# Silu of the convolved channels as one ScalarE function, and another order of the steps in the steady turns of a recurrent mixer

## The edit

Silu of the convolved channels becomes one ScalarE function, in place, near the end of ScalarE's list; VectorE's two steps and the halving of the taps go. In `iteration` the lists of the engines are put in another order; the last turns' own lists stay.

```diff
-                ch(dve.tensor_scalar(taps[:, :, :], taps[:, :, :], 0.5, None, ALU.mult))
...
 GpSimd, iteration:
+                    if z:
+                        clear_x(r, 0)
                     if a:
                         query_decay(p, 0)
-                        query_decay(p, 1)
                     if d:
                         gate_power(done, 0)
                         gate_scale(done, 0)
-                    if z:
-                        clear_x(r, 0)
                     if a:
+                        query_decay(p, 1)
                         query_decay(p, 2)
                         query_decay(p, 3)
+                        query_decay(p, 4)
+                    if z:
+                        clear_x(r, 1)
                     if d:
                         gate_power(done, 1)
                         gate_scale(done, 1)
-                    if z:
-                        clear_x(r, 1)
                     if a:
-                        query_decay(p, 4)
                         query_decay(p, 5)
...
 VectorE:
-                def silu(r, half):
...
-                    dve.scalar_tensor_tensor(y, th, 1.0, y, ALU.add, ALU.mult).then_inc(yy_r, 1)
...
                     if z:
                         eliminate(r, 10, 14)
+                        eliminate(r, 14, 23)
+                        eliminate(r, 23, 24)
                     if a:
-                        weights(p, 1)
+                        query_mask(p, 1)
+                        weights(p, 2)
+                        weights(p, 3)
+                    if z:
+                        eliminate(r, 24, 29)
+                    if d:
+                        residual(done, 0)
+                    if z:
+                        eliminate(r, 29, 31)
+                        turn_inverse(r)
+                    if a:
+                        query_mask(p, 2)
                     if d:
                         gate_mean(done, 1)
                     if z:
-                        eliminate(r, 14, 23)
...
                         gate_silu(r, 0)
                     if a:
+                        weights(p, 4)
                     if z:
+                        gate_silu(r, 1)
                     if a:
                         weights(p, 5)
                     if z:
+                        gate_silu(r, 2)
+                        gate_silu(r, 3)
                     if a:
                         query_mask(p, 3)
+                        weights(p, 6)
+                    if d:
+                        residual(done, 1)
+                    if a:
+                        weights(p, 7)
                     if proj:
                         conv(nxt, 0, 1)
...
                         gated(r, 0)
-                    if proj:
-                        silu(nxt, 0)
-                    if z:
                         gated(r, 1)
-                    if proj:
-                        silu(nxt, 1)
...
 ScalarE:
-                def tanh(r, half):
-                    y = yv[r.par] if half else yqk
+                def silu(r, half):
+                    y = (yv[r.par] if half else yqk)[:, :, :, :].rearrange("p c s t -> p (c s) t")
                     act.wait_ge(conv_r, r.n * 48 + 24 * half + 24)
-                    act.activation(raw[:, 8 * half:8 * half + 8, :, TAPS - 1:].rearrange("p c s t -> p (c s) t"),
-                                   y[:, :, :, :].rearrange("p c s t -> p (c s) t"), ACT.Tanh).then_inc(th_r, 1)
+                    act.activation(y, y, ACT.Silu).then_inc(yy_r, 1)
...
-                    if proj:
-                        tanh(nxt, 0)
-                    if z:
+                        rhs_read(r, 1, 3)
                         x_read(r, 1, 1)
-                        rhs_read(r, 1, 3)
                         x_read(r, 1, 2)
                     if proj:
-                        tanh(nxt, 1)
+                        silu(nxt, 0)
                     if z:
                         x_read(r, 1, 3)
                     if proj:
+                        silu(nxt, 1)
                         decay_terms(nxt, 1)
...
 TensorE, iteration:
                     if z:
                         gate_product(r, 1, proj)
...
                         gate_product(r, 2, proj)
+                        gate_product(r, 3, proj)
+                        value(r, 0, a)
+                    if d:
+                        output_turn(done, 1)
                     if a:
                         products(p, 3)
                     if d:
-                        output_turn(done, 1)
...
                         output_product(done, 1)
                     if z:
-                        value(r, 0, a)
+                        value(r, 1, a)
                         join(r, 0, a)
                         join(r, 1, a)
-                        value(r, 1, a)
-                        join(r, 2, a)
                         value(r, 2, a)
                         value(r, 3, a)
+                        join(r, 2, a)
                         join(r, 3, a)
                         inverse(r, 0)
                         inverse(r, 1)
+                        inverse(r, 2)
...
                         substitute(r, 1, 1)
+                        substitute(r, 1, 2)
                         outputs(r, 0)
-                        substitute(r, 1, 2)
+                        substitute(r, 1, 3)
                         outputs(r, 1)
-                        substitute(r, 1, 3)
                         outputs(r, 2)
                         outputs(r, 3)
```

More of the change, by code:

```diff
@@ L1202, in delta_net @@
         ps = ctx.enter_context(nc.psum_tensor("d_ps", [128, 8, 512], F32))
-        (wz_in, wo_in, wz_r, d_init, xT_in, xz_in, nd_zero, nd_out, ue_in, ud_out, ut_in, qkv_mm, raw_r, tap_r, conv_r, th_r, yy_r,
+        (wz_in, wo_in, wz_r, d_init, xT_in, xz_in, nd_zero, nd_out, ue_in, ud_out, ut_in, qkv_mm, raw_r, tap_r, conv_r, yy_r,
          kq_mm, qm_r, gl_r, dec_mm, e_r, nt_r, qd_r, sel_r, elim_r, z_mm, thz_r, sz_r, vt_mm, p_mm, rc_r, t_mm, xc_r,
@@ L1208, in delta_net @@
                 "wz_in", "wo_in", "wz_ready", "init", "xT_in", "xz_in", "blocks_zeroed", "blocks_out", "blocks_in", "inverse_out", "inverse_in",
-                "qkv_mm", "raw_ready", "tap_ready", "conv_steps", "th_ready", "silu_ready", "kq_mm", "qmasked_ready",
+                "qkv_mm", "raw_ready", "tap_ready", "conv_steps", "silu_ready", "kq_mm", "qmasked_ready",
                 "gl_ready", "dec_mm", "decay_ready", "nt_ready", "qd_ready", "blocks_masked", "inverse_ready", "z_mm",
@@ L1647, in conv @@
                         dve.scalar_tensor_tensor(y, raw[:, t, :, k:k + S], taps[:, t, k:k + 1], y, ALU.mult, ALU.add).then_inc(conv_r, 1)
-                def silu(r, half):
-                    y = yv[r.par] if half else yqk
-                    y = y[:, :, :, :].rearrange("p c s t -> p (c s) t")
-                    th = raw[:, 8 * half:8 * half + 8, :, TAPS - 1:].rearrange("p c s t -> p (c s) t")
-                    dve.wait_ge(th_r, r.n * 2 + half + 1)
-                    dve.scalar_tensor_tensor(y, th, 1.0, y, ALU.add, ALU.mult).then_inc(yy_r, 1)
                 def gated(r, m):
@@ L1666, in iteration @@
                     if a:
-                        query_mask(p, 0)
+                        weights(p, 0)
                     if z:
                         eliminate(r, 9, 10)
-                    if a:
-                        weights(p, 0)
                     if d:
                         gate_mean(done, 0)
+                    if a:
+                        query_mask(p, 0)
+                        weights(p, 1)
                     if z:
                         eliminate(r, 10, 14)
+                        eliminate(r, 14, 23)
+                        eliminate(r, 23, 24)
                     if a:
-                        weights(p, 1)
+                        query_mask(p, 1)
[10 more added lines that the diff above has]
+                        query_mask(p, 2)
                     if d:
@@ L1680, in iteration @@
                     if z:
-                        eliminate(r, 14, 23)
-                    if a:
-                        query_mask(p, 1)
-                    if z:
-                        eliminate(r, 23, 24)
                         gate_silu(r, 0)
                     if a:
[L1688 to L1691, removed]
+                        weights(p, 4)
                     if z:
-                        eliminate(r, 24, 29)
+                        gate_silu(r, 1)
                     if a:
-                        weights(p, 4)
-                        query_mask(p, 2)
                         weights(p, 5)
                     if z:
-                        eliminate(r, 29, 31)
-                        turn_inverse(r)
-                        gate_silu(r, 1)
+                        gate_silu(r, 2)
+                        gate_silu(r, 3)
                     if a:
                         query_mask(p, 3)
+                        weights(p, 6)
+                    if d:
```

(108 more changed lines are left out.)

## The program it belongs to

```python
mixed = hidden @ W_qkv.T                                  # 2048 channels
y = causal_depthwise_conv(mixed, conv_w)                  # 4 taps
q, k, v = split(jax.nn.silu(y))                           # 8, 8 and 16 heads of 64
z = (hidden @ W_z.T)
beta, g = jax.nn.sigmoid(hidden @ W_b.T), -jnp.exp(A_log) * softplus(hidden @ W_a.T + dt_bias)
def step(S, t):
    S = S * exp(g[t])
    S = S + k[t] (v[t] - k[t] S) * beta[t]
    return S, q[t] S                                      # o[t]
h = o * jax.nn.silu(z)
out = (h * rsqrt(mean(h * h) + 1e-6) * norm_weight) @ W_out.T
```

## The kernel as it stood

| what | value |
|---|---|
| median of three runs | 2748.21 us |
| the profiled execution, and its span | 2751.68 us, 2750.0 us |
| busy over the span: PE, PEld, DVE, ACT, POOL | 86%, 66%, 72%, 47%, 31% |
| mean granted TensorE clock | 0.924 of full speed |
| DVE silu step of half the channels, twice a turn (L1654) | 2.05 us |
| ACT Tanh of half the channels, twice a turn (L2031) | 1.73 us |
| DVE, first gated step (L1660) of two turns running | 1181.33 and 1255.34 us |

### Its profile

How to read it: one execution, slowest core, us unless ns; L and a number is a source line. 1 busy time by engine, 2 the same in 40 slices (tenths; PEclk the granted TensorE clock), 3 DMA queues, 4 the chain that set the end, 5 groups by cost and what they waited for, 6 DMA issues and landing times. The chain is left out here.

```text
span 2750.0 us, 53589 instructions
## 1 busy us (share of the span) xinstructions
PE 2363.9 (86%) x19286; PEld 1813.9 (66%) x19286; DVE 1981.4 (72%) x4757; ACT 1304.2 (47%) x3127; POOL 839.3 (31%) x698
## 2 busy tenths in 40 slices
PE   7999998997747998889899989878487958799998
PEld 6777776885725777777777777756374845577654
DVE  4898984333368898988888888897755436787772
ACT  0444443211256777767676777774130214455232
POOL 2111100000113333333333333334876037560110
PEclk9999998998568999999999999998778977899999
DMA  4221001001412221111122222233221862220000
GB/s 158 75 76 29 14 10 51 23 24 44 156 24 51 54 53 46 45 49 50 41 51 53 52 56 55 55 82 83 77 46 25 295 188 75 73 62 1 8 21 28
DMA packets 274614, 169.24 MB, mean 62 GB/s; under 512 B 182863, under 2 KB 250590, under 8 KB 274000
## 3 DMA queue, kind: packets, MB, share of 16 engines
q1 hardware_dynamic: 248221, 140.55, 18.0%
q0 software_dynamic: 26112, 25.03, 3.5%
HBM read 99.49 MB, written 73.45 MB: 63 GB/s over the span
## 5 line engine op out<-in xcount | busy, mean ns | idle before, releaser
L1405 POOL TENSOR_TENSOR qd<-decay,qm 114x456 f32<-114x456 f32 x128 | 162.0, 1285 | 551.8 <-DVE qm L1604 464.3
L2358 PEld LDWEIGHTS d_ps<-d_xT,resid 128*128 128x128 f32 x1024 | 198.0, 195 | 47.1 <-issue 29.7
L2358 PE MATMUL d_ps<-d_xT,resid 128*128 128x228 f32 x1024 | 216.5, 363 | 12.3 <-DMA d_xT<-normed_t 12.3
L1585 DVE TENSOR_TENSOR ue<-ue,elim_tmp 128x30 f32<-128x30 f32 (+14 forms) x480 | 210.2, 438 | 16.8
L3028 POOL DMA_INDIRECT s_eo<-rows_y,slots_all x128 | 153.2, 1197 | 147.4 <-POOLq L2795 109.4
L1583 DVE TENSOR_TENSOR elim_tmp<-ue 128x30 f32<-128x30 f32 (+14 forms) x480 | 178.6, 372 | 25.2 <-issue 9.8
L1647 DVE SCALAR_TENSOR_TENSOR y_v<-raw,taps,y_v 128x228 f32<-128x228 f32 x384 | 163.4, 498 | 45.0 <-ACT y_v L2025 45.0
L1987 ACT ACTIVATE decay<-d_ps,gates 114x114 f32<-114x114 f32 x512 | 137.9, 362 | 83.7 <-DVE nt L1617 48.6
L1647 DVE SCALAR_TENSOR_TENSOR y_qk<-raw,taps,y_qk 128x228 f32<-128x228 f32 x384 | 146.5, 455 | 23.3 <-ACT y_qk L2025 23.3
L1998 ACT ACTIVATE gl<-upto,gates 114x114 f32<-114x114 f32 x512 | 156.1, 392 | 0.5 <-PE d_ps L2346 0.2
L2334 PE MATMUL d_ps<-y_qk 64*114 64x228 f32 x512 | 73.8, 411 | 95.6 <-DVE nt L1617 57.0
(11 more groups left out here) (370 smaller groups left out, 5698.9 us busy)
## 6 DMA issues: line engine op xcount, KB each, us to landing
rows_x<-zero_row SPq DMA_DIRECT2D x4, 2048.0 KB
ue<-blocks_n SPq DMA_DIRECT2D x16, 512.0 KB, 5.1
blocks_u<-ue SPq DMA_DIRECT2D x16, 512.0 KB, 3.0
blocks_v<-on SPq DMA_DIRECT2D x16, 512.0 KB, 3.1
e_x<-rows_x SPq DMA_DIRECT2D x32, 256.0 KB, 4.5
e_gu<-L_ffn_w_gate_up SPq DMA_DIRECT2D x32, 256.0 KB, 4.6
rows_y<-e_y SPq DMA_DIRECT2D x32, 256.0 KB, 3.8
blocks_n<-nt SPq DMA_DIRECT2D x96, 64.0 KB
```

The costliest lines, as they stand in the source:

```text
L1405: pool.tensor_tensor(qd[p.par][s][:, hs(u), :].rearrange("p (a o b) t -> p a o b t", o=2, b=2)[:, :, o], e[o][:, :, :].rearrange("p (a b) ...
L1585: step = dve.tensor_tensor(ue[:, 0:j, j + 1:], ue[:, 0:j, j + 1:], part, ALU.subtract)
L2358: last = pe.matmul(ps[:, f % 2, (t % 2) * W:(t % 2 + 1) * W], w_qkv[:, k, t * 128:(t + 1) * 128], xT[:, k, :], start=(k == 0), stop=(k == ...
```

## Measured

The edit cost 0.92% of the run time.

The changed kernel takes 2774.65 us (median of four runs, 2770.84 to 2779.89) against 2748.98 us before: a ratio of 1.0092, 95% interval 1.0074 to 1.0110. It is slower by about 26 us. The profiled execution has a span of 2771.8 us against 2750.0.

What follows compares the result with a forecast made beforehand. VectorE's elimination and TensorE's solve were taken to alternate as the bound. Terms 6.5 - 3.7 - 1.7 - 2 gave about 0.9 us gained a turn, some 13 us over 14 turns: 2735 us, between 2695 and 2780.

Steps and rivals of the forecast that it cites:

- The copy earlier by 5.4 us: VectorE's elimination: moving steps behind the inverse copy brings it 3.7 us earlier, removing the GpSimd scale collision 1.7 us more.
- The join 13.7 us behind the copy instead of 7.2: Before TensorE's first join: the second mean's chain through GpSimd lengthens the wait after the inverse copy, losing 6.5 us.
- Two us given back in the solve: TensorE around the join: inverse blocks already landed and a value transposition ahead of the join return an estimated 2 us.
- the forecast of 0.9 us gained a turn: Sum per turn, 6.5 - 3.7 - 1.7 - 2: about 0.9 us gained, some 13 us over 14 turns.
- Nothing counted for Silu's table loads: ScalarE: Silu's own table and a load back, 1.28 us each, counted as nothing because there is room ahead of outputs(3).
- VectorE's 4.1 us: Two VectorE silu steps removed, 2.05 us each, lie beside TensorE's solve, so they buy little directly.
- The way to the other side: Strongest contrary case: GpSimd chain costs 6.5 us, only 3.7 return; 2.8 us lost a turn, 2787 us; slower given 0.38.

## Review

### Why the prediction was wrong

The main cause of the outcome: the new order pushes steps from ahead of VectorE's inverse copy to behind it, and they end in work that TensorE must pass before the first join. The copy of the inverse comes 4.95 us earlier (37.27 to 32.32 us of elimination), and the first join, TensorE's first product with the inverse, follows it 7.09 us later than before (14.45 us instead of 7.36). With the old order ahead of the join put back on all engines, and all else as changed, the ratio is 0.9991 (0.9980 to 1.0002) instead of 1.0092, and the wait for the join 7.33 us.

TensorE hardly stands idle for longer by it: 7.85 us a turn, from join to join over the same 12 turns, against 7.10. But one idle stretch of 3.84 us in most turns takes the place of several shorter ones (the longest wait for VectorE was 1.7 us), and the matmuls, the same in number, take 66.94 us a turn instead of 65.22, most of it in the gate products at a lower clock.

- **The copy earlier by 5.4 us** (3.7 us of steps moved behind it and 1.7 us of a collision with GpSimd's scale). It measured 4.95 us. This step held.
- **The join 13.7 us behind the copy instead of 7.2, through mean, power, scale, output turn and output product.** It measured 14.45, so the loss was 7.09 and not 6.5 us a turn. The price was near, in part by luck, as the mechanism was half of it. A second chain of almost the same length runs from the first gate silu through two gate products: TensorE stands idle for 3.84 us for it, and the products then take 5.38 us instead of 3.60 at a granted clock of 0.7. In the one turn of the 12 in which they ran at full speed, TensorE waited 0.82 us for GpSimd's scale instead, and the join came 13.84 us behind the copy: the two chains end within 1 us of each other. Moving the mean and its GpSimd steps back alone left the wait at 13.76 us, moving the gate silu back alone at 15.31; both together gave 11.64, but the elimination paid the same 2.8 us for them, and the time stayed at 2774.78 us. The chain through GpSimd was therefore never the sole price, and the clock was not foreseen at all.
- **Two us given back in the solve, since the inverse blocks would have landed and a value transposition would stand ahead of the join.** This is the step that failed and turned the sign: join to outputs went from 26.20 to 26.41 us. The estimate was too high from the start: before, that wait was 6.1 us over some 11 turns, 0.6 us a turn, and a value transposition takes 0.6. The wait for the blocks did vanish, but in the new order a tap of the convolution stands on ScalarE between two of the reads that the inverse products behind the joins need, and TensorE waits 1.0 us a turn for the later read. This is read off the trace; the tap alone was not moved. The lists of waits from 900 to 1700 us (engine, line, waited for: us in total, times, longest), of the kernel before and of the changed one; L2450 and L2434 are the inverse products:

```profile
PE d_ps L2450 <- DMA ut<-blocks_u: 6.1, 7, 1.1
```

```profile
PE d_ps L2434 <- ACT join L2038: 11.3, 11, 1.2
```

  With 0.2 us lost in place of 2 gained, the forecast of 0.9 us gained a turn becomes a loss of 1.3, and with the measured 7.09 and 4.95 a loss of 2.35; the turn measured 2.36 us longer.
- **Nothing counted for Silu's table loads.** Under the new order it held: with Tanh and VectorE's steps in the same order the solve, from the join to the outputs, took 26.34 us, with Silu 26.41. Under the old order it would not have: Silu alone there made the solve 27.17 us and the kernel 1.0025 of before; with the old order ahead of the join and the new one behind it, the solve was 26.45 us. The Trainium skill, "ScalarE: Activation LUTs", section "What ACT_TABLE_LOAD costs", puts a switch at about 2.66 us, a load of 1.28 us and a drain; here the load measured 1283 ns, and from the end of the copy ahead of it (1334.54) to the start of Silu (1335.85) passed 1.31 us, so no drain showed, and the measured 1.31 us is what counts here.
- **VectorE's 4.1 us, the two silu steps that it no longer does, buy little.** Taken away in the old order, with Silu's table loads in their place, they bought nothing (1.0025 of before). In the changed kernel VectorE is busy 615.71 us of the 800 between 900 and 1700 us, against 704.62 before, and the kernel is slower.
- **The way to the other side** (the chain through GpSimd costs 6.5 us and only the 3.7 of the moved steps come back), 2.8 us lost a turn for 2787 us, is nearly what came: 2.36 us a turn, 2774.65 us. Its two terms, 6.5 us lost and 3.7 won back, were both too small (7.09 and 4.95), and it left out the gate products' chain and the clock.

The new order with Tanh kept was slower still, 1.0136 of before, its join 15.17 us behind the copy. So Silu on ScalarE was worth about 0.4% in the new order and cost 0.25% in the old. Most of the first figure lies in the gate products behind the idle stretch (5.85 us with Tanh, 5.26 with Silu, in the mean of 12 turns); why the clock fell for longer with Tanh stays open.

### What to carry to other kernels

Where one engine's product starts a DMA round trip, clearing steps from ahead of it shortens that engine's stretch by little more than their own time (4.95 us here, for 3.7 us of steps), while each of them may start a chain through slower engines into an in-order queue that the consumer must drain first: price every such chain from its new start to the consumer, not the one that looks longest. When two chains have nearly the same length, undoing one shows nothing, and here undoing both ahead of the copy only moved the cost (2774.78 us); undo the whole stretch before a theory is dropped. A gap that a reorder opens on TensorE can cost more than its length, since the matmuls behind it may run at the lower clock, as they did in 11 of 12 turns here.

### What the runs showed of the hardware

GpSimd's first affine select of the blocks (a masking step on the blocks that VectorE eliminates next), 1552 ns in the mean of 11 turns of the kernel before, took 9.45 us in the changed one. VectorE ran its 48 convolution steps without a break over it (timeline of the changed kernel, DVE then POOL):

```profile
1315.27 8.88 DVE L1646 SCALAR_TENSOR_TENSOR y_qk<-raw,taps,y_qk 128x228 f32<-128x228 f32 x24
1324.07 8.89 DVE L1646 SCALAR_TENSOR_TENSOR y_v<-raw,taps,y_v 128x228 f32<-128x228 f32 x24
...
1324.64 9.45 POOL L1446 TENSOR_SCALAR_AFFINE_SELECT ue<-ue 128x1024 f32<-128x1024 f32 x1 [5.72 <-DMA ue<-blocks_n]
1334.31 1.27 POOL L1450 TENSOR_SCALAR_AFFINE_SELECT ue<-ue 128x1024 f32<-128x1024 f32 x1 [0.23 <-POOL ue L1446]
```

The select ends 1.13 us after VectorE's series (1334.09 against 1332.96), as if it had begun only then; in the kernel before the series is broken by waits for ScalarE. The Trainium skill, "SBUF — State Buffer", section "Who interferes with whom", says that a VectorE instruction with two SBUF inputs contends with a GpSimd instruction that reads SBUF; the convolution step has two such inputs, and the trace agrees. It cost nothing here: the blocks were ready at 1335.58 and the next elimination began at 1344.95.

The clock's part was not fixed by the order of steps alone, nor by the length of the gap. In the changed kernel the two gate products behind the gap took 5.07 to 6.51 us in 11 of 12 turns and 3.69 us in one; that one stood behind a gap of 3.84 us, and in another turn they took 5.38 us, at a granted clock of 0.68, behind a gap of 2.16 us. With the second mean and the first gate silu both moved back, the same kernel joined 10.08 or 11.75 us behind the copy by the clock.
